# Value products summed in groups of four instead of three, six sums by TensorE instead of eight

### What does this kernel compute?

```python
w = softmax(sc, axis=-1)                          # 11 offsets per head and token
tele = einsum('bhsk,bhskd->bhsd', w, vg)          # weighted sum of 11 shifted copies of v
conv_h = causal_conv_7_taps(v)
low = (fq @ kv) / (z + 1e-6)
h = tele + conv_h + low
return h @ Wo
```

### What does the change do?

The groups become four products long, so a half has three groups and a sequence six. GpSimd makes 14 additions per sequence instead of 12; VectorE makes three as before, at products 5, 13 and 21 instead of 10, 16 and 22. TensorE makes six sums instead of eight. In the last group TensorE takes the sum of the first three products, now finished by GpSimd and before by VectorE, and the last product by itself. The ring keeps six buffers, and the waits that free a buffer follow the new groups.

```diff
@@ -70,7 +70,8 @@
 
 
 
-OWN_FIRST = (3, 5, 7)
+NGROUP, GROUP = 3, 4
+OWN_FIRST = (1, 3, 5)
 
 def unit(n):
 
@@ -103,7 +104,7 @@
 
 def pool_adds(group):
 
-    return sum(1 if g in OWN_FIRST else 2 for g in range(min(group + 1, 7)))
+    return sum(GROUP - 1 - (g in OWN_FIRST) - (g == 2 * NGROUP - 1) for g in range(group + 1))
 
 
 def own_adds(group):
@@ -384,9 +385,9 @@
         low_ready = sem("low_ready", 4)
         wbc_psum = sem("wbc_psum", 24)
         wv_prod = sem("wv_prod", 24)
-        wv_pool = sem("wv_pool", pool_adds(7))
-        wv_own = sem("wv_own", own_adds(7))
-        wv_acc = sem("wv_acc", 8)
+        wv_pool = sem("wv_pool", pool_adds(2 * NGROUP - 1))
+        wv_own = sem("wv_own", own_adds(2 * NGROUP - 1))
+        wv_acc = sem("wv_acc", 2 * NGROUP)
         hsumT_ready = sem("hsumT_ready", 4)
         wo_psum = sem("wo_psum", 4)
 
@@ -599,17 +600,17 @@
 
             def ripple(seq):
                 for hf in range(2):
-                    for g in range(4):
-                        first = 1 if 4 * hf + g in OWN_FIRST else 0
-                        if (hf, g) == (1, 3):
-                            break
-                        for a in range(first, 2):
-                            u = 12 * hf + 3 * g + a + 1
+                    for g in range(NGROUP):
+                        n = NGROUP * hf + g
+                        first = 1 if n in OWN_FIRST else 0
+                        adds = GROUP - 2 if n == 2 * NGROUP - 1 else GROUP - 1
+                        for a in range(first, adds):
+                            u = 12 * hf + GROUP * g + a + 1
                             pool.wait_ge(wv_prod, nth(seq, wv_prod, u + 1))
                             if a == 1 and first:
-                                pool.wait_ge(wv_own, nth(seq, wv_own, own_adds(4 * hf + g)))
-                            elif a == 1:
-                                pool.wait_ge(wv_pool, nth(seq, wv_pool, pool_adds(4 * hf + g) - 1))
+                                pool.wait_ge(wv_own, nth(seq, wv_own, own_adds(n)))
+                            elif a >= 1:
+                                pool.wait_ge(wv_pool, nth(seq, wv_pool, pool_adds(n) - adds + a))
                             pool.tensor_tensor(prods[:, u % NPROD], prods[:, u % NPROD],
                                                prods[:, (u - 1) % NPROD], ALU.add)\
                                 .then_inc(wv_pool, 1)
@@ -762,7 +763,7 @@
                     if hf == 1:
                         normalise(seq, 1, xs, 0)
                     for c in range(NC):
-                        act.wait_ge(wv_acc, nth(seq, wv_acc, 4 * hf + 4))
+                        act.wait_ge(wv_acc, nth(seq, wv_acc, NGROUP * (hf + 1)))
                         act.activation(hsumT[:, c, HALF * hf:HALF * hf + HALF], PS[:, sum_bank(hf) + c], ACT.Copy)\
                             .then_inc(hsumT_ready, 1)
 
@@ -1099,12 +1100,11 @@
                     dve.wait_ge(wbc_psum, nth(seq, wbc_psum, u + 1))
                     if u >= NPROD:
                         v = u - NPROD
-                        if v % 3 == 2:
-                            dve.wait_ge(wv_acc, nth(seq, wv_acc, v // 3 + 1))
-                        elif v % 3 == 1:
-                            dve.wait_ge(wv_pool, nth(seq, wv_pool, pool_adds(v // 3)))
-                        elif v // 3 not in OWN_FIRST:
-                            dve.wait_ge(wv_pool, nth(seq, wv_pool, pool_adds(v // 3) - 1))
+                        i = v % GROUP
+                        if i == GROUP - 1:
+                            dve.wait_ge(wv_acc, nth(seq, wv_acc, v // GROUP + 1))
+                        elif i > 0 or v // GROUP not in OWN_FIRST:
+                            dve.wait_ge(wv_pool, nth(seq, wv_pool, pool_adds(v // GROUP) - GROUP + 2 + i))
                     if u == 0:
                         dve.wait_ge(qk_summed, nth(seq, qk_summed, 21))
                     pair = 4 + 2 * (u % 2)
@@ -1128,12 +1128,12 @@
 
                 def own_add(hf, o):
 
-                    u, g = 12 * hf + o, o // 3
-                    if o % 3 == 1 and 4 * hf + g in OWN_FIRST:
+                    u, g = 12 * hf + o, NGROUP * hf + o // GROUP
+                    if o % GROUP == 1 and g in OWN_FIRST:
                         dve.wait_ge(wv_prod, nth(seq, wv_prod, u + 1))
                         dve.tensor_tensor(prods[:, u % NPROD], prods[:, u % NPROD], prods[:, (u - 1) % NPROD],
                                           ALU.add).then_inc(wv_own, 1)
-                        dve.wait_ge(wv_own, nth(seq, wv_own, own_adds(4 * hf + g)))
+                        dve.wait_ge(wv_own, nth(seq, wv_own, own_adds(g)))
 
                 soft_split(0)
                 soft_max(seq, 1)
@@ -1598,17 +1598,17 @@
                                   start=(n == 0), stop=False)
 
                 def accumulate(hf, g):
-                    u = 12 * hf + 3 * g + 2
-                    if (hf, g) == (1, 3):
-                        pe.wait_ge(wv_own, nth(seq, wv_own, own_adds(7)))
+                    u = 12 * hf + GROUP * g + GROUP - 1
+                    if (hf, g) == (1, NGROUP - 1):
+                        pe.wait_ge(wv_pool, nth(seq, wv_pool, pool_adds(2 * NGROUP - 1)))
                         for c in range(NC):
                             pe.matmul(PS[:, sum_bank(hf) + c], ident[:], prods[:, (u - 1) % NPROD, c],
                                       start=False, stop=False)
                         pe.wait_ge(wv_prod, nth(seq, wv_prod, u + 1))
                     else:
-                        pe.wait_ge(wv_pool, nth(seq, wv_pool, pool_adds(4 * hf + g)))
+                        pe.wait_ge(wv_pool, nth(seq, wv_pool, pool_adds(NGROUP * hf + g)))
                     for c in range(NC):
-                        last = pe.matmul(PS[:, sum_bank(hf) + c], ident[:], prods[:, u % NPROD, c], start=False, stop=(g == 3))
+                        last = pe.matmul(PS[:, sum_bank(hf) + c], ident[:], prods[:, u % NPROD, c], start=False, stop=(g == NGROUP - 1))
                     last.then_inc(wv_acc, 1)
 
                 def out_tokens(tp):
@@ -1628,21 +1628,21 @@
                 for t in (6, 7):
                     fkv_tile(t)
                 between = {0: [(kv_sum, 0)], 1: [(kv_sum, 1)], 3: [(tap, 0, 1)], 4: [(low_z,)],
-                           6: [(accumulate, 0, 0), (low, 0)], 7: [(tap, 0, 2), (low, 1)],
-                           8: [(accumulate, 0, 1), (low, 2)], 9: [(low, 3)], 10: [(weights_to_channels, 1, (0, 1))],
-                           11: [(accumulate, 0, 2), (weights_to_channels, 1, (2,))]}
+                           6: [(low, 0)], 7: [(accumulate, 0, 0), (low, 1)],
+                           8: [(tap, 0, 2), (low, 2)], 9: [(low, 3)], 10: [(weights_to_channels, 1, (0, 1))],
+                           11: [(accumulate, 0, 1), (weights_to_channels, 1, (2,))]}
                 for o in range(NO + 1):
                     spread_weight(0, o)
                     for what, *which in between.get(o, ()):
                         what(*which)
-                between = {0: [(tap, 1, 0)], 1: [(accumulate, 0, 3)], 2: [(tap, 1, 1)], 4: [(tap, 1, 2)],
-                           5: [(accumulate, 1, 0)], 7: [(out_tokens, 0)], 8: [(accumulate, 1, 1)],
-                           9: [(out_tokens, 1)], 10: [(accumulate, 1, 2)]}
+                between = {0: [(tap, 1, 0)], 2: [(tap, 1, 1)], 3: [(accumulate, 0, 2)], 5: [(tap, 1, 2)],
+                           7: [(accumulate, 1, 0)], 8: [(out_tokens, 0)], 10: [(out_tokens, 1)],
+                           11: [(accumulate, 1, 1)]}
                 for o in range(NO + 1):
                     spread_weight(1, o)
                     for what, *which in between.get(o, ()):
                         what(*which)
-                accumulate(1, 3)
+                accumulate(1, NGROUP - 1)
                 pe.wait_ge(hsumT_ready, nth(seq, hsumT_ready, 4))
                 transpose_h(seq, 1, 0)
                 for tp in (2, 3):
```

### Where does the old version spend its time?

How to read it: one execution, slowest core, us unless ns; L and a number is a source line. 1 busy time by engine, 2 the same in 40 slices (tenths; PEclk the granted TensorE clock), 3 DMA queues, 4 the chain that set the end, 5 groups by cost and what they waited for, 6 DMA issues and landing times. The chain is left out here.

```text
span 2385.5 us, 23846 instructions
## 1 busy us (share of the span) xinstructions
PE 1958.9 (82%) x7336; PEld 933.1 (39%) x7336; DVE 1967.5 (82%) x2568; ACT 1225.4 (51%) x1764; POOL 1037.8 (44%) x561
## 2 busy tenths in 40 slices
PE   4688887878878788887888888788887878878788
PEld 2244244532435234452353423444244532535224
DVE  1868997789976998769987799867997689977898
ACT  4226852279323882248641585316852278423883
POOL 3231942339332491416804186041951339323491
PEclk9899998999989999999999999899998999989999
DMA  3002100020000200003000210002100020000200
GB/s 105 1 18 45 27 1 19 18 53 18 1 19 18 63 9 19 1 18 71 1 19 0 53 36 1 19 17 46 27 1 19 18 53 18 1 19 18 62 9 18
DMA packets 36214, 58.41 MB, mean 24 GB/s; under 512 B 7200, under 2 KB 26912, under 8 KB 36064
## 3 DMA queue, kind: packets, MB, share of 16 engines
q1 hardware_dynamic: 36064, 56.60, 9.5%
HBM read 14.64 MB, written 8.39 MB: 10 GB/s over the span
## 5 line engine op out<-in xcount | busy, mean ns | idle before, releaser
L628 POOL TENSOR_TENSOR arena<-arena 128x1024 f32<-128x1024 f32 x200 | 468.0, 2363 | 286.4 <-DVE arena L1343 265.1
L613 POOL TENSOR_TENSOR arena<-arena 128x1024 f32<-128x1024 f32 x96 | 226.0, 2358 | 607.3 <-DVE arena L1122 463.2
L1343 DVE TENSOR_TENSOR_SCAN arena<-PS,arena 128x1024 f32<-128x1024 f32 x144 | 321.6, 2277 | 5.2 <-issue 5.2
L1770 PE MATMUL PS<-arena,phasesum 128*32 128x512 f32 x832 | 307.3, 638 | 0.0
L669 ACT ACTIVATE h<-xs,neg_mr,rstd 128x256 f32<-128x256 f32 x192 | 99.6, 589 | 357.5 <-DVE neg_mr L1004 357.5
L1480 PE MATMUL PS<-arena,wqkv 128*128 128x512 f32 x432 | 215.2, 631 | 35.3 <-ACT arena L710 26.2
L1018 DVE TENSOR_TENSOR arena<-arena 128x1024 f32<-128x1024 f32 x162 | 192.3, 1241 | 46.2 <-POOL arena L580 44.2
L1498 PE MATMUL PS<-arena,headsum 128*32 128x512 f32 x756 | 154.3, 711 | 50.4 <-DVE arena L1018 31.6
L843 ACT ACTIVATE PS<-arena,theta 128x1024 int32<-128x1024 f32 x128 | 142.8, 1116 | 95.3 <-DVE arena L1283 55.3
L1126 DVE TENSOR_TENSOR arena<-PS,arena 128x1024 f32<-128x1024 f32 x112 | 135.0, 1217 | 64.0 <-PE PS L1584 48.9
L1447 PE MATMUL PS<-hT,w_in_q 128*128 128x512 f32 x256 | 139.5, 690 | 48.0 <-ACT arena L853 48.0
(11 more groups left out here) (187 smaller groups left out, 4024.9 us busy)
## 6 DMA issues: line engine op xcount, KB each, us to landing
arena<-arena SPq DMA_DIRECT2D x256, 128.0 KB, 2.4
x_in<-in_x_dram SPq DMA_DIRECT2D x9, 1024.0 KB, 5.3
out_dram<-arena SPq DMA_DIRECT2D x8, 1024.0 KB, 4.9
wqkv<-in_Wqkv_dram SPq DMA_DIRECT2D x1, 768.0 KB, 6.8
kernelof<-const_kernelof_dram SPq DMA_DIRECT2D x1, 512.0 KB, 5.9
xs<-in_W_in_q_dram SPq DMA_DIRECT2D x1, 512.0 KB, 8.2
mask<-const_mask_dram SPq DMA_DIRECT2D x1, 384.0 KB, 5.9
arena<-const_spread_dram SPq DMA_DIRECT2D x1, 384.0 KB, 6.6
```

Source lines behind the costliest of these rows:

```text
L613: pool.tensor_tensor(prods[:, u % NPROD], prods[:, u % NPROD], prods[:, (u - 1) % NPROD], ALU.add)\
L628: pool.tensor_tensor(g[:, part], g[:, part], qpT[:, q], ALU.mult).then_inc(done, 1)
L1343: dve.tensor_tensor_scan(g[:, a], flat, trig_ring[n % 3][:, a], 0.0, ALU.mult, ALU.add)\
L1770: mm = pe.matmul(PS[a:a + 32, 6 + hf], phasesum[:], num_ring[n % NNUM][:, part, HALF * hf:HALF * hf + HALF], start=(mh == 0 and part == 0) ...
```

### How long did it take before?

| | |
|---|---|
| time, median of 3 runs | 2391.08 us (2389.13 to 2393.46) |
| time of the profiled execution | 2387.66 us, span 2385.5 us |
| TensorE busy | 1958.9 us (82%) |
| VectorE busy | 1967.5 us (82%) |
| GpSimd busy | 1037.8 us (44%) |
| ScalarE busy | 1225.4 us (51%) |
| additions of products on GpSimd (L613) | x96, 226.0 us, 2358 ns each |
| identity matmuls on TensorE (L1611) | x256, 130.1 us, 632 ns each |

### What was predicted before the run?

TensorE's work order sets the pace: at most 3.44 us saved per sequence, about 1.8 us from the second half, first half even to 0.3 us worse, net about 1.5 us, 12 us in all, giving 2379 us (2363 to 2396).

### Faster or slower?

Slower: a run takes 1.1% more time than it did.

The changed kernel takes 2417.16 us (median of 4 runs, 2413.30 to 2419.26) against 2390.20 us before (median of 4 runs as well): 1.0109 of the time before, 95% interval 1.0091 to 1.0126. That is slower by 27 us, where 12 us faster was predicted. The profiled execution took 2413.30 us, with a span of 2411.3 us, 25.8 us longer than the span before.

What follows compares the result with a forecast made beforehand.

Steps and rivals of the forecast that it cites:

- The first half: First half of each sequence: TensorE has slack early on, new collisions eat the gain; even to 0.3 us worse.
- GpSimd's collisions: First half: the softmax split's second step waits up to 2 us behind GpSimd's addition; VectorE's addition at product 21 may too.
- way to a slower time: Each half: one full GpSimd addition, 2.37 us, in VectorE's path, 4.7 against 3.44 us saved, 2401 us; slower had chance 0.17.
- The second half: Second half of each sequence: ends about 1.8 us earlier, then bound by VectorE's products of 1.23 us and by ring buffers.
- two waits of VectorE for spread weights: Second half: VectorE waits 1.32 and 0.94 us before two products because a 1.72 us sum stands between two spreads.
- the gain pass to the end of the sequence: Whole sequence: a net gain of about 1.5 us per sequence, 12 us in all.

### Why was the prediction wrong?

**The main cause.** The loss comes from TensorE being left without work in the first half of each sequence. Before, the first group's sum filled the time in which TensorE waits for the normaliser of the low-rank part. The change moved that sum behind the first low-rank matmul, and VectorE's own addition, now at product 5, made the normaliser 1.47 us later. TensorE idled 2.27 us (third sequence) at the lower granted clock (1.2 GHz), and the clock stayed there: on average 7.4 us of each sequence between products 5 and 12 were at the lower level instead of 2.4, the moved sum took 3.60 us, and product 12 came 2.21 us late. With this one sum put back ahead of the low-rank matmul the kernel took 2391.2 us instead of 2417.2, against 2389.6 us for the kernel before. With the order kept and useless matmuls put into the wait it took 2393.2 us, although TensorE then has more to do. With the normaliser made ahead of VectorE's own addition the wait fell to 0.80 us, product 12 was 0.42 us late and the kernel took 2404.0 us. The run with the useless matmuls shows that it is the idle TensorE and its clock, and not the sum's place. Of the 25.8 us by which the profiled execution grew, 17.7 us (8 x 2.21) were lost by product 12; the rest of the account stands under "What followed".

The Trainium skill, "TensorE: Matmul & The Clock Gate", section "What's actually happening", says that the throttled state is the default and that activity releases it. The traces agree: in the third sequence the stretch from product 5 to 12 had a mean clock of 0.94 with the wait filled, and 0.77 with it left empty.

**The first half.** The prediction took it as even to 0.3 us worse, because TensorE had slack there, and named GpSimd's collisions as the only thing that would eat the gain. This step failed: product 12 came 2.21 us late on average. The error was to count a sum taken out of one place as a saving, without asking what TensorE would do there instead, and to put a change of the granted clock at nothing. That the clock is low there showed in the profile before, where the sum in that place took 2.71 us, and not 1.88.

**The collisions.** The prediction's way to a slower time was that GpSimd's longer chains would stand in VectorE's path. They did: the second step of the split of the softmax weights took 1.96 us instead of 0.56, and VectorE's own addition at product 21 took 2.25 us instead of 1.23. The first one set nothing. With the first sum put ahead it remains (1.97 us), products 6 and 7 stay 1.47 and 2.88 us late, and product 12 is on time: VectorE used to wait for spreads between products 7 and 12, and the delay went into that slack. The second one is not the loss either, since with the first sum put ahead it remains (2.24 us) and product 23 is 1.08 us early, but it probably cost the second half about a microsecond, as told below.

The Trainium skill, "SBUF — State Buffer", section "Who interferes with whom", says that a VectorE instruction with two SBUF inputs contends with a GpSimd one that reads SBUF, over shared ports that the first to issue holds alone. The traces agree: GpSimd added from 703.48 to 705.98, and the split's second step, started at 704.44, ended at 706.40, and not 0.56 us after its start.

**The second half.** The prediction expected 1.8 us per sequence from it; from product 12 to product 23 the change gave 1.05 us. The direction held, and the size was too large by about 0.7 us. The way there was another than the prediction's. It named two waits of VectorE for spread weights, 1.32 us before product 13 and 0.94 us before product 21, and put both down to a sum between two spreads. Before product 13 it was no sum but a tap (L1597, ahead of the spread L1584), as TensorE's two lines of before show, and both waits are still there after the change, as VectorE's four lines of after show:

```profile
709.74 1.96 PE L1597 MATMUL PS<-arena,tap_w 128*128 128x512 f32 x4 [0.34 <-ACT hT L801]
711.53 0.60 PE L1584 MATMUL PS<-hT,spread 96*128 96x512 bf16 x2
```

```profile
720.40 0.75 DVE L1120 SCALAR_TENSOR_TENSOR arena<-PS,conv_a,arena 128x512 f32<-128x512 f32 x1 [1.32 <-PE PS L1584]
...
734.39 1.23 DVE L1126 TENSOR_TENSOR arena<-PS,arena 128x1024 f32<-128x1024 f32 x1 [0.94 <-PE PS L1584]
735.65 2.25 DVE L1134 TENSOR_TENSOR arena<-arena 128x1024 f32<-128x1024 f32 x1
738.11 1.22 DVE L1126 TENSOR_TENSOR arena<-PS,arena 128x1024 f32<-128x1024 f32 x1 [0.21 <-DVE arena L1134]
```

By the traces the gain arose at product 17, which came 1.84 us earlier after product 12 than before: VectorE's own addition of 1.23 us, moved from product 16 to product 13, went into time in which VectorE had waited, and a wait of 0.58 us for a sum to free a ring buffer was gone. From product 21 to product 23 VectorE has no wait above 0.21 us, so the stall of its addition there, 2.25 - 1.23 = 1.02 us, moves products 22 and 23 by about as much. That is an estimate; no run takes the stall away.

**What followed.** The prediction let the gain pass to the end of the sequence. In its place the granted clock fell between product 23 and the second half of the next layer's keys, 4.7 us per sequence at the lower level where the kernel before had none, and 1.90 us were lost. In the third sequence of the changed kernel the gates of the next layer (L1456) took 4.76 us instead of 3.62, here before and then after:

```profile
749.88 1.91 PE L1437 MATMUL PS<-ident,h 128*128 128x128 f32 x8 [1.90 <-ACT h L669]
751.63 3.62 PE L1456 MATMUL PS<-wr,arena 128*128 128x256 f32 x16
```

```profile
757.02 2.17 PE L1437 MATMUL PS<-ident,h 128*128 128x128 f32 x8 [1.90 <-ACT h L670]
758.98 4.76 PE L1456 MATMUL PS<-wr,arena 128*128 128x256 f32 x16
763.58 3.60 PE L1657 MATMUL PS<-arena,wk 128*128 128x512 f32 x8
```

The wait of 1.90 us ahead of it is the same as before the change, so that wait alone doesn't make the clock fall; what TensorE did ahead of it differs. With the first sum put back ahead of the low-rank matmul the fall is still there: product 23 is 1.08 us early and the keys are 0.37 us late, which is why that kernel comes out even and not faster. Useless matmuls in the 2.03 us in which TensorE waits for the last group's sum cut the low clock there from 4.7 to 2.6 us per sequence and the loss to 1.0 us, and that kernel took 2409.6 us. With the first sum put ahead as well, two kernels with one and two such fillings took 2389.8 and 2389.3 us, not clearly different from before: in their profiled executions what was kept up to the keys was lost again by the next sequence. So even the repaired change wins nothing, and what decides in which later stretch the clock falls stays open.

### What carries over to other kernels?

A matmul taken out of an in-order queue is a saving only if the engine was short of time at that place. Where it filled a wait, moving it leaves a hole, and when the granted clock is low there, the work behind the hole is paid at half speed: look at the clock column and at the durations of the neighbours, and try to keep some work ready ahead of TensorE's waits. Here that gave back 24 us at one wait and, on top of the repaired order, nothing clear at another. A fall in TensorE's busy time much smaller than the work taken out (4.1 us of 27.5 here) was the sign of it.

### What was not expected of the hardware?

Adding useless work made the changed kernel faster, though not faster than the kernel before: four matmuls per sequence, 21.6 us of busy time in all by the trace, took the time from 2417.2 to 2393.2 us. And the granted clock fell in a layer that the change does not touch: the same matmuls of the next layer's gates ran at 3.62 us before and at 4.76 us after the change, behind the same wait of 1.90 us.
